# Splitting the first head's score maxima between the opening of an attention stage and its first window

**Profiler page.** The page is one execution under the profiler, slowest core; times in us unless marked ns, Lnnn a source line. Parts: engine busy times, 40 slices in busy tenths (PEclk is TensorE's granted clock), DMA queues, the critical chain, the costliest instruction groups (busy, mean ns, idle before and its releaser), DMA issues. The chain is left out here.

```text
span 2120.2 us, 25547 instructions
## 1 busy us (share of the span) xinstructions
PE 1998.7 (94%) x8290; PEld 1423.8 (67%) x8290; DVE 1773.6 (84%) x1964; ACT 1458.5 (69%) x1800; POOL 1548.2 (73%) x767
## 2 busy tenths in 40 slices
PE   7999999998689999999999999999999999999867
PEld 5777777776457667666766766676676767666545
DVE  5677777655678998998999899899989989999885
ACT  4555455444257887887888787787878878787754
POOL 4332233232068999899899899999989999999862
PEclk9999999997789999999999999999999999999987
DMA  6111211300502230312213031231313213030000
GB/s 185 51 31 41 41 25 17 70 26 1 123 0 40 50 73 13 71 33 57 55 37 70 14 75 38 47 69 24 70 19 70 54 39 70 12 75 12 6 0 20
DMA packets 78942, 96.77 MB, mean 46 GB/s; under 512 B 32055, under 2 KB 35559, under 8 KB 78431
## 3 DMA queue, kind: packets, MB, share of 16 engines
q1 hardware_dynamic: 78814, 95.15, 20.5%
HBM read 43.19 MB, written 1.42 MB: 21 GB/s over the span
## 5 line engine op out<-in xcount | busy, mean ns | idle before, releaser
L608 POOL TENSOR_TENSOR p_l<-p_raw,p_h 128x1024 fp32r<-128x1024 f32 x512 | 1241.4, 2455 | 147.8 <-ACT p_h L1256 132.6
L1253 ACT ACTIVATE p_raw<-ps 128x1024 f32<-128x1024 f32 x512 | 567.2, 1108 | 242.8 <-PE ps L880 241.9
L1580 DVE TENSOR_REDUCE m_part<-ps 128x1 f32<-128x1024 f32 x480 | 584.5, 1218 | 125.7 <-PE ps L857 124.8
L1256 ACT ACTIVATE p_h<-ps 128x1024 fp32r<-128x1024 f32 x512 | 523.8, 1023 | 0.0
L879 PE MATMUL ps<-qa,ka 128*128 128x512 f32 x1024 | 445.8, 435 | 2.0 <-ACT m_t L1224 2.0
L880 PE MATMUL ps<-qb,kb 65*128 65x512 f32 x1024 | 409.2, 400 | 0.0
L894 PE MATMUL ps<-p_h,v_hl 128*128 128x512 f32 x1024 | 403.0, 394 | 1.0 <-POOL p_l L608 0.6
L1574 DVE TENSOR_REDUCE l_sum<-p_raw 128x128 f32<-128x1280 f32 x256 | 377.0, 1476 | 0.4
L857 PE MATMUL ps<-ka,qa 128*128 128x512 f32 x960 | 314.9, 409 | 11.9 <-DVE m_part L1580 11.8
L897 PE MATMUL ps<-p_l,v_hl 128*64 128x512 f32 x1024 | 321.6, 395 | 0.0
L1560 DVE TENSOR_REDUCE p_raw<-p_raw 128x128 f32<-128x1024 f32 x256 | 308.9, 1208 | 12.7 <-ACT p_raw L1253 12.7
(11 more groups left out here) (206 smaller groups left out, 2406.4 us busy)
## 6 DMA issues: line engine op xcount, KB each, us to landing
g_bc<-g_scratch SPq DMA_DIRECT2D x64, 256.0 KB, 5.2
xn<-r_scratch SPq DMA_DIRECT2D x59, 256.0 KB, 4.1
qa<-qk_hi SPq DMA_DIRECT2D x112, 128.0 KB, 2.4
ka<-qk_hi SPq DMA_DIRECT2D x56, 128.0 KB, 2.4
kb<-qk_hi SPq DMA_DIRECT2D x56, 128.0 KB, 2.4
ka<-xn SPq DMA_DIRECT2D x28, 128.0 KB, 2.3
qb<-xn SPq DMA_DIRECT2D x28, 128.0 KB, 2.3
ka<-qk_low SPq DMA_DIRECT2D x28, 128.0 KB, 3.7
```

The lines of the kernel that those rows point to most:

```text
L608: nc.gpsimd.tensor_tensor(p_l[:, g % 4, :, :], slots(g), p_h[:, g % 4, :, :].bitcast(fp32), ALU.subtract).then_inc(pl_done, 1)
L1253: af(slots(g), s_t, ACT.Exp).then_inc(raw_done, 1)
L1256: af(p_h[:, g % 4, :, :], s_t, ACT.Exp).then_inc(ph_done, 1)
L1580: nc.vector.tensor_reduce(m_part[:, it, half:half + 1], ps[:, 4:6, :].rearrange("p b n -> p (b n)"), AX.X, ALU.max).then_inc(s_max, 1)
```

**Old kernel.**

| what | before |
|---|---|
| time, median of 3 (us) | 2122.22 (2121.25 to 2123.95) |
| the profiled execution: its time, its span (us) | 2122.15, 2120.2 |
| PE (TensorE) busy over the span | 94% |
| DVE (VectorE) busy | 84% |
| POOL (GpSimd) busy | 73% |
| ACT (ScalarE) busy | 69% |
| 540 to 600 us: PE / DVE busy (us of 60) | 38.4 / 41.5 |
| 620 to 700 us: PE / DVE busy (us of 80) | 79.1 / 71.2 |

**Computes.**

```python
x = x + 0.5 * _L0_ffn_ref(_layernorm(x), ...)       # mixture of experts
x = x + _L0_attn_ref(_layernorm(x), ...)            # a recurrence over time
x = x + 0.5 * _L0_ffn_ref(_layernorm(x), ...)
x = x + 0.5 * _L1_ffn_ref(_layernorm(x), ...)       # quantised feed-forward
x = x + _L1_attn_ref(_layernorm(x), ...)            # <- here
x = x + 0.5 * _L1_ffn_ref(_layernorm(x), ...)

def _L1_attn_ref(x, gamma, w_qkv, w_out):
    xn = rms_norm(x, gamma)
    q, k, v = (xn @ w_qkv) ...                      # 16 heads of 64
    sim = jnp.einsum('bhid,bhjd->bhij', q * scale, k)
    attn = jax.nn.softmax(sim, axis=-1)
    out = jnp.einsum('bhij,bhjd->bhid', attn, v)
    return out.reshape(b, n, 1024) @ w_out
```

**Patch.** Head 0 alone is projected first and moved by 16 transfers that the row scores need, then by the 8 others, then head 1 by its 24. After the first two of head 0's first 12 pairs, head 1's projections and the value projections go in between the pairs; these 12 pairs use banks 4 to 7 in turn. After them the first part of the maxima (queries 0 to 511) is turned and sent, and the window starts. Its chunk 0 takes the other 20 pairs of head 0, by `OPENING_MAXIMA`, in banks 4 and 5; chunks 1 to 3 take head 1's 32 pairs. The second part of head 0's maxima is turned at the end of chunk 0, and head 1's first part in chunk 2 in place of chunk 1.

```diff
+OPENING_MAXIMA = ((3, 3, 3, 3, 3, 3, 2, 0), (1, 1, 2, 1, 1, 2, 1, 2), (1, 1, 2, 1, 1, 2, 1, 2), (1, 1, 2, 1, 1, 2, 1, 1))
+OPENING_END, OPENING_TURN_END, OPENING_TURN = 6, (2, 1), (4, "turn", 0)
...
+        def maxima_plan(head, c):
+
+            if isinstance(head, int) and head == 0:
+                if c == 0:
+                    return 0, OPENING_MAXIMA[0], FIRST_MAXIMA
+                return 1, OPENING_MAXIMA[c], sum(map(sum, OPENING_MAXIMA[1:c]))
+            return head + 1, PAIRS_OF_MAXIMA[c], sum(map(sum, PAIRS_OF_MAXIMA[:c]))
...
-            for head in range(2):
-                for n in range(NC):
-                    at = NC * head + n
-                    move_high(head, head, n, low_half[:, chunk(at)])
-                    move_low(head, head, n, high_half[:, chunk(at)])
+            for n in range(NC):
...
+                sp.wait_ge(hi_done, n + 1)
+                for dst, src in ((ka[0][DH:128, cols], hi[DH:128, :]), (qa[0][0:DH, cols], hi[0:DH, :]), (qa[0][DH:128, cols], hi[0:DH, :])):
+                    sp.dma_start(dst.bitcast(fp32), src).then_inc(first_moved[n], 16)
+                sp.wait_ge(lo_done, n + 1)
+                sp.dma_start(ka[0][0:DH, cols].bitcast(fp32), lo[DH:128, :]).then_inc(first_moved[n], 16)
+            for n in range(NC):
...
+                for dst, src in ((kb[0][0:DH, cols], hi[DH:128, :]), (qb[0][0:DH, cols], lo[0:DH, :])):
+                    sp.dma_start(dst.bitcast(fp32), src).then_inc(rest_moved, 16)
+            for n in range(NC):
+                move_high(1, 1, n, low_half[:, chunk(NC + n)])
+                move_low(1, 1, n, high_half[:, chunk(NC + n)])
...
             maxima_row(0, 0, 0)
-            maxima_row(0, 0, 1)
...
-                pe.wait_ge(s_max, PRIME + MAXIMA * head + q)
+                free = q if head > 0 or q >= FIRST_MAXIMA else max(q - 1, 0)
+                pe.wait_ge(s_max, PRIME + MAXIMA * head + free)
                 for b in range(2):
-                    last = mm(ps[:, 4 + b, :], qa[par][:, it * 128:it * 128 + 128], ka[par][:, chunk(2 * half + b)],
+                    last = mm(ps[:, first_bank + b, :], qa[par][:, it * 128:it * 128 + 128], ka[par][:, chunk(2 * half + b)],
                               start=True, stop=True)
...
-                    maxima = PAIRS_OF_MAXIMA[c][g] if has_next else 0
+                    maxima = counts[g] if has_next else 0
                     if maxima > 0:
-                        score_pair(head + 1, 1 - par, next(pairs))
+                        score_pair(of, of % 2, next(pairs))
...
-                    if maxima > 1:
-                        score_pair(head + 1, 1 - par, next(pairs))
+                    for _ in range(1, maxima):
+                        score_pair(of, of % 2, next(pairs))
...
-                for it in range(NT):
-                    if it == 1:
-                        pe.wait_ge(v_out, V_STEPS)
-                    if it >= 2:
-                        pe.wait_ge(s_max, PRIME + 2 * (it - 1))
-                    for c in range(NC):
-                        last = mm(ps[:, 4 * ((it + 1) % 2) + c, :], qa[0][:, it * 128:it * 128 + 128], ka[0][:, chunk(c)],
-                                  start=True, stop=True)
-                    last.then_inc(s_ps, 2)
-                pe.wait_ge(s_max, PRIME + MAXIMA)
-                turn_maxima(0, 0, 0, 4)
-                turn_maxima(0, 0, 1, 5)
-                pe.wait_ge(mt_done, 2)
+                pe.wait_ge(qkw_lo, 1)
+                for n in range(NC):
+                    project_qk(0, n, n)
+                for q in range(FIRST_MAXIMA):
+                    score_pair(0, 0, q, 4 + 2 * (q % 2))
+                    if 1 <= q <= NC:
...
+                        project_qk(1, n, n)
+                    elif NC < q <= 2 * NC:
...
+                        project_v(b, b)
+                pe.wait_ge(s_max, PRIME + FIRST_MAXIMA)
+                turn_maxima(0, 0, 0, 6)
+                pe.wait_ge(mt_done, 1)
+                pe.wait_ge(v_out, V_STEPS)
+                pe.wait_ge(rest_moved, 16 * 2 * NC)
                 wait_hi_moved(pe, 1, 1, NC - 1)
```

More of the change, by code:

```diff
@@ L238, in macaron_kernel @@
         hi_moved = [sem("hi_moved0"), sem("hi_moved1")]
+        first_moved, rest_moved = [sem(f"first_moved{n}") for n in range(NC)], sem("rest_moved")
         lo_moved = [[sem(f"lo_moved{i}{j}") for j in range(2)] for i in range(2)]
@@ L280, in wait_hi_moved, with wait_first_moved @@
         def wait_hi_moved(eng, head, par, n):
-            eng.wait_ge(hi_moved[par], 16 * MOVES_HI * (2 * (head - par) + n + 1))
+            eng.wait_ge(hi_moved[par], 16 * MOVES_HI * (2 * (head - (2 if par == 0 else par)) + n + 1))
         def wait_lo_moved(eng, head, par, n):
-            eng.wait_ge(lo_moved[par][n % 2], 16 * MOVES_LO * (head - par + n // 2 + 1))
+            eng.wait_ge(lo_moved[par][n % 2], 16 * MOVES_LO * (head - (2 if par == 0 else par) + n // 2 + 1))
+        def wait_first_moved(eng, n):
+            eng.wait_ge(first_moved[n], 16 * 4)
         def slots(g):
@@ L294, in spare_plan @@
             plan = []
-            for at, kind, n in SPARE[c]:
+            opening = isinstance(head, int) and head == 0
+            if opening and c == 0:
+                return [(7, "turn", 1)]
+            for at, kind, n in SPARE[c] + ((OPENING_TURN,) if opening and c == 2 else ()):
                 if kind == "v" and not (project and par == 0):
@@ L301, in spare_plan @@
                     continue
-                if kind == "turn" and n == 1 and isinstance(head, int) and head == 0:
+                if kind == "turn" and opening and c != 2:
                     continue
@@ L308, in spare_plan @@
                 plan.append((at, kind, n))
-            return plan
+            return sorted(plan)
+        def maxima_plan(head, c):
[4 more added lines that the diff above has]
+            return head + 1, PAIRS_OF_MAXIMA[c], sum(map(sum, PAIRS_OF_MAXIMA[:c]))
         def wait_x(eng, k, c):
@@ L451, in window @@
                         move_low(head + 1, 1 - par, 3, qk_low[1])
-                    if c == 0 and not (isinstance(head, int) and head == 0):
+                    if c == 0:
                         maxima_row(head, par, 1)
@@ L469, in window @@
                         load_sums(*summed)
-                    if c == 1 and not last:
+                    if c == (2 if isinstance(head, int) and head == 0 else 1) and not last:
                         maxima_row(head + 1, 1 - par, 0)
@@ L480, in _ @@
             load_qk(1)
-            for head in range(2):
-                for n in range(NC):
-                    at = NC * head + n
-                    move_high(head, head, n, low_half[:, chunk(at)])
-                    move_low(head, head, n, high_half[:, chunk(at)])
+            for n in range(NC):
+                cols = chunk(n)
+                hi, lo = low_half[:, cols], high_half[:, cols]
+                sp.wait_ge(hi_done, n + 1)
[4 more added lines that the diff above has]
+            for n in range(NC):
+                cols = chunk(n)
+                hi, lo = low_half[:, cols], high_half[:, cols]
+                for dst, src in ((kb[0][0:DH, cols], hi[DH:128, :]), (qb[0][0:DH, cols], lo[0:DH, :])):
[3 more added lines that the diff above has]
+                move_low(1, 1, n, high_half[:, chunk(NC + n)])
             sp.wait_ge(qkw_lo, 2)
@@ L846, in project_v, with score_pair @@
                 last.then_inc(v_ps, 1)
-            def score_pair(head, par, q):
+            def score_pair(head, par, q, first_bank=4):
                 it, half = PAIR_AT[q]
-                if q == PAIR_AT.index((0, half)):
+                if q == PAIR_AT.index((0, half)) and head == 0:
+                    for n in (2 * half, 2 * half + 1):
+                        wait_first_moved(pe, n)
+                elif q == PAIR_AT.index((0, half)):
                     wait_hi_moved(pe, head, par, 2 * half + 1)
@@ L933, in main_chunk @@
                 plan = [] if last else spare_plan(head, c, par, project, has_next)
-                pairs = iter(range(sum(map(sum, PAIRS_OF_MAXIMA[:c])), MAXIMA))
+                of, counts, start = maxima_plan(head, c)
+                pairs = iter(range(start, MAXIMA))
                 for g in range(GROUPS):
                     scores_t(head, par, c, g)
-                    maxima = PAIRS_OF_MAXIMA[c][g] if has_next else 0
+                    maxima = counts[g] if has_next else 0
                     if maxima > 0:
-                        score_pair(head + 1, 1 - par, next(pairs))
+                        score_pair(of, of % 2, next(pairs))
                     if g == PV_LAG:
@@ L1023, in attention @@
                 pe.wait_ge(l1_const, L1_CONST)
[L1024 to L1034, removed]
@@ L1035, in attention @@
-                wait_hi_moved(pe, 0, 0, NC - 1)
-                for n in (NC - 2, NC - 1):
-                    wait_lo_moved(pe, 0, 0, n)
-                for it in range(NT):
```

(58 more changed lines are left out.)

**After the run.** The edit cost 1.2% of the run time.

The changed kernel takes 2145.73 us (median of 4, 2137.59 to 2149.32), the kernel before 2121.73 us beside it: a ratio of 1.0121, 95% interval 1.0093 to 1.0149, so 24.0 us slower.

The account below looks back on a forecast made before the run. The prediction took SyncE's queue to limit the opening, and the alternation of reduction and matmuls in one set of banks to limit chunk 0. Its terms: 2122 - 23 + 30 + 11 = 2140 us, range 2126 to 2152 us.

Parts of the forecast that it names:

- The sign and the mechanism: Attention opening and head 0's window: slower (chance 0.82), as matmuls and reduction wait for each other in banks 4 and 5.
- The gain at the start: Attention opening: only 12 pairs come first, SyncE's queue becomes the limit, first scores near 575.2 us; gain 23 us.
- Chunk 0: 30 us of loss forecast: Head 0's window, chunk 0: 20 pairs at 2.05 us plus about 9 us, 50 us against 20.4 us before.
- The 20 pairs at 2.05 us each, 41 us: Chunk 0: matmuls and reduction take turns in banks 4 and 5, 2.05 us a pair, 41 us for 20.
- a possible extra: Sparse chunk 0: a lower granted clock may add some us; not in the sum.
- The 9 us put beside the pairs: Chunk 0: about 9 us for the first scores, the sums and the last group, added to the pairs' 41 us.
- Chunks 1 to 3: 11 us forecast: Eight groups get a second pair, 1.1 to 2.05 us each; VectorE's idle time takes some; loss 11 us.
- The forecast's way to a faster kernel: Chunk 0: reductions overlap matmuls, 1.22 us each, some 30 us; later chunks add 5 us; 2114 us; chance of faster 0.12.

**Why the prediction was right, and which terms were off.**

**The sign and the mechanism.** The forecast was 2140 us against 2122, and 2145.73 us was measured. It said that the earlier start is paid for twice over, because the pairs moved into head 0's window have one set of two banks, so that matmuls and reduction take turns. (A pair is two matmuls of row scores and the reduction that takes their maximum.) This is the main cause, and it is shown: with only nine of the twenty pairs of chunk 0 given a second set of banks, same work otherwise, those nine took 10.96 us and not 21.05 us, and the kernel 2135.36 us and not 2145.73 us. A part of this, about 3.3 us, is a higher clock: in one set, but with extra matmuls that raised the clock, the first nine pairs took 17.80 us. With all 32 pairs of head 0 put back ahead of the window, where they have two sets, it took 2116.18 us, 29.5 us less than the changed kernel, while the new order of projections and moves stayed. The Trainium skill, page "PSUM — Partial Sum Buffer", section "Summary: rules for kernel authors", asks for a different bank when PSUM is read while a matmul runs. These pairs keep to it by waiting, so no run here shows what breaking it does; the traces show what keeping to it costs with one set: 2.05 us a pair at the full clock, against 1.22 us in two.

**The gain at the start: 23 us forecast, 23.0 us measured.** The step took the end of SyncE's queue of transfers as the new limit, as only 12 pairs come ahead of the window. Counted from VectorE's first work on the projections, the first transposed scores came after 35.45 us in place of 58.49 us, and TensorE stood 8.05 us for the row of maxima behind the last transfer.

**Chunk 0: 30 us of loss forecast, 32.3 us measured (52.72 us against 20.41 us).** Two sizes were off, in opposite directions. The 20 pairs at 2.05 us each, 41 us, hold only at the full clock: with extra matmuls in chunk 0, and the granted clock at 1.00 but for the first pairs, they took 40.99 us, in the changed kernel 45.89 us, since the clock was at 0.50 for much of the chunk and a pair then took 2.54 us. The forecast named this clock as a possible extra and left it out of the sum; it is 4.7 us of chunk 0. The 9 us put beside the pairs, for the first scores, the sums and the last group, were 6.8 us: VectorE's sums of the exponentials, 1.21 us each, mostly fitted into the waits between the pairs, as a step with such a sum in it took 2.26 us at the full clock and not 2.05 us. The Trainium skill, page "TensorE: Matmul & The Clock Gate", section "A second HAM failure mode: psum-queue depth-cycling", tells of a kernel that cycles through PSUM banks, in which short idle spells between groups of matmuls make the clock swing between its two levels. The trace agrees: with no wait of TensorE over 1.32 us inside chunk 0, the granted clock was 0.50 until 590 us, 1.00 from 600 to 605 us and 0.75 from 610 to 615 us.

**Chunks 1 to 3: 11 us forecast, 15.65 us measured; this is the term that was mis-sized.** The step let VectorE's idle time take a share of the eight groups that get a second pair. It took less than thought: with head 0's maxima all ahead of the window, so that chunk 0 held no pairs and only chunks 1 to 3 were crowded, these took 86.74 us in place of 73.32 us. That is 13.4 us, 1.68 us for each doubled group, as each second pair's matmuls wait for the first pair's reduction and the two reductions start 2.03 us apart. The remaining 2.2 us went with a slow clock at the head of chunk 1, 0.61 from 625 to 630 us. The second row of head 0's maxima leaves only after the last of the 20 pairs, which the forecast didn't see; TensorE waits 2.96 us for it, and this counts in chunk 0. But the late row is not what lengthens chunks 1 to 3: with nine pairs in two sets of banks TensorE waited the same 2.96 us for it, the clock stayed at 1.00, and these chunks took 86.37 us. Each of these stretches was read in one execution, and no run changed the clock there alone.

**The forecast's way to a faster kernel** was that matmuls and reductions would overlap in chunk 0. They can, as the nine pairs in two sets show, but the change left them in one set.

**What to carry to other kernels.**

Before moving work from a place where it has two sets of buffers to one where it has a single set, take the full turn (producer, hand-over, consumer, hand-over) as its price, not the busy time of the busier engine: here 2.05 to 2.54 us against 1.22 us. Filling a wait with work only pays while each group gets no more of it than its own matmuls can hide; one pair in a group cost nearly nothing, a second one 1.68 us, and in groups of three each pair took the whole turn. The early start of the projections and the first maxima can be kept without the crowding: with all of head 0's pairs ahead of the window the opening was 6.7 us shorter than before in the trace, though the times (2116.18 us against 2121.90 us) do not prove a gain.

**What the runs showed of the hardware.**

Extra matmuls into an idle bank made chunk 0 shorter, not longer (48.02 us against 52.72 us): they fitted into TensorE's waits, and the granted clock was 1.00 from 590 us on, 7 us into the chunk, where without them it was 0.50 for the first 16 us and then went up and down. Reductions that follow one another without a wait start every 1.14 us though each shows 1.22 us (23 of them in 26.11 us), so each record reaches a little into the next, and a rate should be taken from starts.
